# Reordering the grouped-attention layer: four value products behind the second query projection, masks ahead of reciprocals and additions

### What is the reference?

```python
q = rope((layernorm(x) @ wq) by 32 heads of 128)
k = rope((ctx @ wk) by 8 heads); v = (ctx @ wv) by 8 heads
scores = einsum('bhgqd,bhkd->bhgqk', q, k) / sqrt(128)
w = softmax(where(mask, scores, -1e9))
x = x + (einsum('bhgqk,bhkd->bhgqd', w, v) by rows) @ wo
```

### What does the change do?

In each head the second half's mask (M) now comes ahead of the first half's reciprocal (N) on VectorE. The additions of outputs get a token of their own (J, in layer 0 only), so that they can stand later in VectorE's order than the matmuls (O) on TensorE: two of them move behind the next head's first mask. The four value products (PV) now all stand behind the second query projection, where two of them stood ahead of it. The turned values (W) stand ahead of the second exponentials.

```diff
     def steps(self, j, kind):
+        def added(units):
+            return [("J", unit[0], 0) for unit in units]
+
+        pv1, o1, o0 = tagged("PV", 1, 4), tagged("O", 1, B), tagged("O", 0, B)
...
-        head = s[0] + m[0] + low + e[0] + n[0]
-        start = head + q[0] + s[1] + m[1] + d[0] + e[1] + n[1]
+        late = {1: o1[2:4], 2: o1[6:8], 3: o0[2:4]}.get(j, [])
+        late = [] if opening and j < 3 else added(late)
+        head = s[0] + m[0] + late + low + e[0]
+        start = head + q[0] + s[1] + m[1] + n[0] + d[0]
+        ends = e[1] + n[1]
         if j == 0:
...
-            return (item["O1"] + start + pv[0] + pv[1] + q[1] + d[1] + a[0] + pv[2] + pv[3] + h[0]
-                    + a[1] + o[0] + h[1] + o[1] + o[2] + o[3] + item["QA"] + end)
+            return (item["O1"] + start + ends + q[1] + d[1] + pv1[0] + pv1[1] + a[0] + pv1[2] + pv1[3] + h[0] + a[1]
+                    + o1[0] + added(o1[0:1]) + h[1] + o1[1] + added(o1[1:2]) + o1[2] + o1[3] + item["QA"] + end)
         if j == 1:
...
-            return (item["KV"] + start + w[0] + w[1] + q[1] + d[1] + a[0] + o[4] + h[0]
-                    + a[1] + o[5] + h[1] + o[6] + o[7] + end)
+            return (item["KV"] + start + w[0] + w[1] + ends + q[1] + d[1] + a[0] + o1[4] + added(o1[4:5]) + h[0]
+                    + a[1] + o1[5] + added(o1[5:6]) + h[1] + o1[6] + o1[7] + end)
         if j == 2:
             pv = tagged("PV", 0, 4)
-            turned_values = w[0] + w[1] if opening else []
-            return (item["O0"] + start + turned_values + pv[0] + pv[1] + q[1] + d[1] + a[0] + pv[2] + pv[3] + h[0]
-                    + a[1] + o[0] + h[1] + o[1] + o[2] + o[3] + end)
+            if opening:
+                before, between = w[0] + w[1] + ends, pv[0] + pv[1]
+            else:
+                before, between = ends, pv[0] + pv[1]
+            return (item["O0"] + start + before + q[1] + d[1] + between + a[0] + pv[2] + pv[3] + h[0] + a[1]
+                    + o0[0] + added(o0[0:1]) + h[1] + o0[1] + added(o0[1:2]) + o0[2] + o0[3] + end)
         if closing:
-            return head + o[4] + o[5] + s[1] + m[1] + e[1] + n[1] + o[6] + o[7] + end
+            return (head + o0[4] + o0[5] + s[1] + m[1] + n[0] + added(o0[4:6]) + ends + o0[6] + o0[7] + added(o0[6:8])
+                    + end)
...
-                        elif unit[0] == "O":
+                        elif unit[0] == "J" or unit[0] == "O" and layer is L1:
+                            unit = unit[1] if unit[0] == "J" else unit
```

More of the change, by code:

```diff
@@ L53, in steps @@
     def steps(self, j, kind):
+        def added(units):
+            return [("J", unit[0], 0) for unit in units]
+        pv1, o1, o0 = tagged("PV", 1, 4), tagged("O", 1, B), tagged("O", 0, B)
         if kind == "end":
-            return [] if j else ([("I", "O1", 0), ("L", 3, 0), ("L", 3, 1)] + [("PV", 1, n) for n in range(4)]
-                                 + [("O", 1, b) for b in range(B)])
+            out = [t for unit in o1 for t in unit + added([unit])]
+            return [] if j else [("I", "O1", 0), ("L", 3, 0), ("L", 3, 1)] + pv1[0] + pv1[1] + pv1[2] + pv1[3] + out
         opening, closing = kind == "first", kind == "last"
@@ L68, in steps @@
+        ends = e[1] + n[1]
         if j == 0:
-            pv, o = tagged("PV", 1, 4), tagged("O", 1, B)
             if opening:
-                return start + q[1] + d[1] + a[0] + own[0] + h[0] + a[1] + h[1] + item["QA"] + end
-            return (item["O1"] + start + pv[0] + pv[1] + q[1] + d[1] + a[0] + pv[2] + pv[3] + h[0]
-                    + a[1] + o[0] + h[1] + o[1] + o[2] + o[3] + item["QA"] + end)
+                return start + ends + q[1] + d[1] + a[0] + own[0] + h[0] + a[1] + h[1] + item["QA"] + end
+            return (item["O1"] + start + ends + q[1] + d[1] + pv1[0] + pv1[1] + a[0] + pv1[2] + pv1[3] + h[0] + a[1]
+                    + o1[0] + added(o1[0:1]) + h[1] + o1[1] + added(o1[1:2]) + o1[2] + o1[3] + item["QA"] + end)
@@ L74, in steps @@
         if j == 1:
-            o = tagged("O", 1, B)
             if opening:
-                return start + q[1] + d[1] + a[0] + own[1] + h[0] + a[1] + h[1] + item["KV"] + end
-            return (item["KV"] + start + w[0] + w[1] + q[1] + d[1] + a[0] + o[4] + h[0]
-                    + a[1] + o[5] + h[1] + o[6] + o[7] + end)
-        o = tagged("O", 0, B)
+                return start + ends + q[1] + d[1] + a[0] + own[1] + h[0] + a[1] + h[1] + item["KV"] + end
+            return (item["KV"] + start + w[0] + w[1] + ends + q[1] + d[1] + a[0] + o1[4] + added(o1[4:5]) + h[0]
+                    + a[1] + o1[5] + added(o1[5:6]) + h[1] + o1[6] + o1[7] + end)
@@ L86, in steps @@
         if closing:
-            return head + o[4] + o[5] + s[1] + m[1] + e[1] + n[1] + o[6] + o[7] + end
+            return (head + o0[4] + o0[5] + s[1] + m[1] + n[0] + added(o0[4:6]) + ends + o0[6] + o0[7] + added(o0[6:8])
+                    + end)
         p = tagged("Q", 0)
         pd, pa, ph = ([[(x, unit[0], 0)] for unit in p] for x in "DAH")
-        return (item["QB"] + start + q[1] + d[1] + a[0] + h[0] + a[1] + h[1]
+        return (item["QB"] + start + ends + q[1] + d[1] + a[0] + h[0] + a[1] + h[1]
@@ L91, in steps @@
                 + p[0] + pd[0] + p[1] + pd[1] + pa[0] + v[0] + ph[0] + pa[1] + v[1] + ph[1]
-                + o[4] + o[5] + o[6] + o[7] + end)
+                + o0[4] + o0[5] + o0[6] + o0[7] + added(o0[4:8]) + end)
     def kind(self, i):
```

### What did one profiled run look like?

How to read it: one execution, slowest core, us unless ns; L and a number is a source line. 1 busy time by engine, 2 the same in 40 slices (tenths; PEclk the granted TensorE clock), 3 DMA queues, 4 the chain that set the end, 5 groups by cost and what they waited for, 6 DMA issues and landing times.

```text
span 1696.9 us, 26516 instructions
## 1 busy us (share of the span) xinstructions
PE 1597.2 (94%) x8810; PEld 1370.8 (81%) x8810; DVE 1163.2 (69%) x2017; ACT 842.2 (50%) x2154; POOL 656.1 (39%) x443
## 2 busy tenths in 40 slices
PE   4799999999999997988999999999999999999977
PEld 3688888888887886767888888898888988888854
DVE  7678787888878786775655556555565556665577
ACT  4646565565656554324445444454445444454432
POOL 3434344443434324843333242332424333242323
PEclk9899999999999998988999999999999999999977
DMA  5101011110101002011011111101111010111001
GB/s 188 38 13 51 25 37 37 37 37 25 49 25 37 25 14 68 13 53 39 27 53 37 42 40 39 53 28 51 40 39 52 26 53 30 49 40 39 25 1 50
DMA packets 27139, 68.92 MB, mean 41 GB/s; under 512 B 4224, under 2 KB 9920, under 8 KB 27104
## 3 DMA queue, kind: packets, MB, share of 16 engines
q1 hardware_dynamic: 26816, 68.29, 12.0%
q10 hardware_dynamic: 288, 0.20, 0.0%
HBM read 66.37 MB, written 2.10 MB: 40 GB/s over the span
## 4 chain that ended last, share of the span: by engine, by line
PE 53%; DVE 3%; POOL 3%; ACT 1%; issue 0%; DVEq 0%
PE ring L918 21%; PE ring L933 11%; PE ring L945 10%; PE ring L1018 2%; PE scores L971 2%; PE turned L999 2%; PE ring L1189 1%; PE ring L1020 1%; PE scores L973 1%; PE ring L1211 0%; PE ring L1264 0%; POOL prod L1880 0%; DVE xT_lo L1309 0%; POOL PVO L1885 0%; DVE prod L1350 0%
## 5 line engine op out<-in xcount | busy, mean ns | idle before, releaser
L711 ACT ACTIVATE probs<-probs,nmax 128x128 f32<-128x128 f32 x512 | 199.5, 391 | 344.4 <-DVE nmax L1450 344.3
L1790 POOL TENSOR_TENSOR probs<-probs,rsum 128x512 f32<-128x512 f32 x128 | 133.2, 1040 | 567.6 <-DVE rsum L1460 453.8
L945 PE MATMUL ring<-wO_hi,PVO 128*128 128x512 f32 x1024 | 326.5, 392 | 0.0
L945 PEld LDWEIGHTS ring<-wO_hi,PVO 128*128 128x128 f32 x1024 | 192.3, 188 | 43.6 <-DVE PVO L1390 2.8
L1466 DVE TENSOR_TENSOR xs<-ring,xs 128x512 f32<-128x512 f32 x256 | 170.3, 685 | 62.7 <-PE ring L945 61.3
L945 PE MATMUL ring<-wO_lo,PVO 128*128 128x512 f32 x512 | 199.5, 390 | 0.0
L933 PE MATMUL ring<-wKV_hi,cT_hi 128*128 128x256 f32 x512 | 149.7, 292 | 0.0
L933 PE MATMUL ring<-wKV_hi,cT_lo 128*128 128x256 f32 x512 | 145.5, 284 | 0.0
L933 PE MATMUL ring<-wKV_lo,cT_hi 128*128 128x256 f32 x512 | 145.3, 284 | 0.0
L971 PE MATMUL scores<-KT,QT_hi 128*128 128x256 f32 x512 | 129.9, 331 | 15.8 <-DVE QT_lo L1419 8.4
L1779 POOL TENSOR_TENSOR wO_lo<-raw,wO_hi 128x1024 fp32r<-128x1024 f32 x33 | 79.0, 2393 | 150.2 <-ACT wO_hi L655 150.2
(11 more groups left out here) (260 smaller groups left out, 4234.4 us busy)
## 6 DMA issues: line engine op xcount, KB each, us to landing
raw<-in_stream SPq DMA_DIRECT2D x111, 512.0 KB, 3.2
xs<-in_x SPq DMA_DIRECT2D x2, 1024.0 KB, 9.3
table<-in_position_bias SPq DMA_DIRECT2D x32, 64.0 KB, 1.7
out<-xs SPq DMA_DIRECT2D x8, 256.0 KB, 2.1
rot<-in_ctx_t SPq DMA_DIRECT2D x1, 512.0 KB, 7.8
prod<-in_ctx_t SPq DMA_DIRECT2D x1, 512.0 KB, 8.6
neg<-in_ctx_t SPq DMA_DIRECT2D x1, 512.0 KB, 9.1
raw<-in_ctx_t SPq DMA_DIRECT2D x1, 512.0 KB, 9.9
```

The costliest lines, as they stand in the source:

```text
L711: ins = act.activation(p, p, ACT.Exp, bias=nmax[:, u, t:t + 1], accum_out=ssum[:, u, t:t + 1])
L945: mm = pe.matmul(bank[:], OT[a][:, h, b * S:(b + 1) * S], W["O"][e][:, h * D:(h + 1) * D], start=(h == 0 and k == 0), stop=(h == 1 and k = ...
L1790: pool.tensor_tensor(p, p, rsum[:, u, :].rearrange("p (b a) -> p b a", a=1).to_broadcast([128, 4, S]), ALU.mult).then_inc(p_ready, 1)
```

### How fast was the old version?

| | us |
|---|---|
| median of 3 runs (lowest, highest) | 1699.92 (1698.54, 1703.05) |
| the profiled execution's own time | 1698.68 |
| its span in the profile | 1696.9 |
| TensorE matmuls busy (share) | 1597.2 (94%) |
| VectorE busy | 1163.2 (69%) |
| ScalarE busy | 842.2 (50%) |
| GpSimd busy | 656.1 (39%) |
| TensorE busy, 427 to 502 us, one middle iteration of layer 0 | 72.80 of 75.00 |
| VectorE busy there | 61.05 of 75.00 |
| one output addition on VectorE, mean | 0.685 |

### Did it help?

Run time stayed within half a per cent, down by 0.24%.

The changed kernel takes 1695.02 us in the median (1693.14 to 1697.47), beside 1698.69 us (1697.65 to 1703.6) for the kernel before on the same chip. The ratio is 0.9976, with a 95% interval of 0.9965 to 0.9986. The profiled execution took 1694.87 us.

The account below looks back on a forecast made before the run. The prediction took TensorE to bound layer 0, idle only in short waits in the repeated iterations. Its terms summed as 1699.9 - 4.9 - 1.5 + 1.7 = 1695 us, with a range of 1688 to 1702.

Parts of the forecast that it names:

- the first iteration: First iteration of layer 0: the value products' 4.9 us wait for the turned values is won once, all of it.
- the loop: Repeated iterations of layer 0: a net loss of 0.25 us an iteration, 1.7 us over seven.
- the rest: Last iteration: the second mask leaves its place behind two additions; about 1.5 us of a 3.5 us probabilities wait go.
- The products in the loop: Fourth value product in repeated iterations: waits for the projection's rotary pass, ending about 0.65 us later; 9.4 us not won.
- The earlier masks: VectorE in repeated iterations: estimated gain 0.3 us at head 0, about 0.75 us at head 2 with two additions moved.
- Heads 1 and 2: Repeated iterations: net -0.1 us at these heads, where the turned lows now stand behind two additions.

### Why was the prediction right, and where its terms were not?

**The time.** 1695 us was forecast and 1695.0 measured. This is partly luck. The terms of the forecast summed to 4.7 us less than a time before of 1699.9 us; measured was 3.7 us less than 1698.7. In the profiles the first iteration won 8.7 us where 4.9 were forecast, the loop lost 4.3 where 1.7 were, and the rest, put at a gain of 1.5, lost 0.6.

**The main cause.** The gain is made once, in the first iteration of layer 0, and the loop gives more than half of it back. With the new order in the first iteration alone the kernel took 1691.9 us beside 1699.3 before (-7.4); with the new order everywhere else it took 1703.6 (+4.4). In the first iteration TensorE's value products waited 4.9 us at head 2 (heads 0 to 3 are an iteration's four query heads) for the low part of the turned, that is transposed, values, which VectorE makes; with a projection ahead of them and the low part made earlier they wait 0.5 us. In the other iterations the fourth value product now waits for a projection to be rotated, and these waits grew from 9.4 to 18.0 us.

**The products in the loop: mechanism right, size too small.** The prediction said that the four value products behind the projection would not lose their wait but change its releaser, because in a ring of four banks the fourth product then waits for the projection's rotary pass (two copies on ScalarE and the cosine product on VectorE) instead of the first product's low part. It did: 13 waits of 9.4 us for the low part became 13 of 18.0 us for the cosine product. Behind the exponentials the release was put at 2.0 us instead of 1.35; it took 2.19. So the wait was forecast to end 0.65 us later at head 0 and at head 2. Putting two products back ahead of the projection in the loop, with all else new, brought the kernel to 1684.4 us, with head 0 0.85 us and head 2 0.66 us shorter in each of seven iterations: 0.85 and 0.66 us are what the products' place costs.

**The earlier masks: about as large as forecast.** With the second mask ahead of the first reciprocal the prediction gave 0.3 us at head 0, and with two additions moved behind the mask 0.75 us at head 2. From the start of the head's first scores to that of its second exponentials it was 432.78 - 425.51 = 7.27 us before and 426.42 - 419.41 = 7.01 us after, so 0.26. In the kernel with two products put back, where masks, additions and turned values stayed new, head 0 was 0.25 us and head 2 0.66 us shorter than before the change. The undersized term is therefore the products' wait at head 0, 0.85 us instead of 0.65: head 0 lost 0.6 us where 0.35 were forecast. Heads 1 and 2 were put at -0.1 us together and came out at 0.0. An iteration lost 0.6 us instead of 0.25, and seven lost 4.3 us instead of 1.7.

**The first iteration: the wait was right, the clock was missed.** All of the 4.9 us wait for the turned values was counted as won; 4.4 of it was. With the products put back ahead of the projection the wait was 3.3 us, with the turned values put back behind the exponentials 2.2, with both new 0.5. The prediction did not see that the products behind the long wait also ran at half clock: twelve matmuls took 2.90 us behind the 4.9 us and the 3.3 us wait and 1.6 to 1.65 at full clock. With the shorter wait this 1.3 us goes as well, and head 2 won 5.3 us.

**Head 1 of the first iteration: 3.5 us in the profile that are not the change's for certain.** The stretch from head 1's second scores to head 2's second scores took 17.0 us before and 13.5 after, because the clock was at half from head 2's first scores on before and full after. The same instructions of heads 0 and 1 took 26.8 to 28.1 us in five profiles and 29.8 in a sixth; the old order took 30.2 and 30.4. With the mask alone moved in the first iteration, which is all that the change does up to there, the time was 1698.8 us beside 1699.3, a ratio of 0.9994 (0.9984 to 1.0004). By this interval the mask alone is worth at most 0.16% (2.7 us) on average. Of the 7.4 us that the new order gains in the first iteration, 5.3 are seen at head 2; whether the rest comes from this stretch stays open.

**The end of layer 0.** About 1.5 us were expected from the second mask of the last iteration leaving its place behind two additions; the waits for the probabilities there went from 3.5 to 2.5 us. The gain did not reach the total: the kernel after was 4.5 us ahead at the scores of the last iteration's head 3, and 3.9 us at the end of the span. In the 49 us behind these scores TensorE's mean granted clock was 0.89 before (631.57 to 680.00 us) and 0.83 after (627.09 to 676.00 us). That this took the gain is not shown.

### What carries over to other kernels?

When a unit moves in a ring of buffers, look at which unit it now follows four places on, and price that unit's release, not only the wait that is to be removed: a projection that is released after three steps on two engines is a worse neighbour than a product released after two. A change that is written for the loop should be measured in the loop: here the loop's 4.4 us loss was hidden behind a gain of 7.4 us made once at the start, and the change without the moved products in the loop gives 1684.4 us, 14.8 us less than before. A long wait of TensorE may cost more than its length, because the matmuls behind it can run at half clock: here twelve of them took 2.90 us instead of 1.6 behind a wait of 4.9 us.

### What did the runs show of the hardware?

The value products ran at half of TensorE's clock (1.2 GHz) behind waits of 4.9 us in the three profiles that had them and behind one of 3.3 us in the one that had it: twelve matmuls took 2.90 us. Behind one of 2.2 us the clock stayed full (2.4 GHz). Behind the idle times ahead of the first scores of head 2 in the first iteration the length did not decide: behind 2.28 us it was 1.00, and behind 2.27 us, with the same instructions on TensorE, it was 0.50 for the next projection, whose matmuls then started 0.43 us apart instead of 0.23. The Trainium skill (TensorE: Matmul & The Clock Gate, Part 1) says that the number of matmuls at the lower clock at a kernel's start differs from run to run of one kernel. The traces show the like in the middle of running kernels that have the same instructions up to there, with 26.8 to 29.8 us for the same two heads. Comparing two profiles of one execution each, a difference of 3.5 us in such a stretch can't be put down to a change of order by itself.
